# Second feed-forward products added into the expert outputs' accumulator, 256 columns at a time

## The chip, the cores and the metric

The kernel runs on the 8 cores of one Trainium2 chip. Every core does the same program on its own 256 of the 2048 tokens; the cores exchange nothing. The metric is the device time in microseconds of the slowest core, and lower is better.

## What is computed

One transformer block with two parallel branches on the normalized input, both added to the input:

```python
x = L0_attn_x                        # 1 x 2048 x 128
xn = _layernorm(x, axis=-1)
x = x + _L0_attn_ref(xn, ...) + _L0_ffn_ref(xn, ...)
```

The first branch is a block of its own: layer norm, attention of 16 heads over fixed offsets (0 to 32, 48, 64, 96, 128, 192), a gate, an output projection, and then a feed-forward part:

```python
x = x + attn_out
xn2 = _ln(x, ln2_g, ln2_b)
ffn = jax.nn.gelu(xn2 @ fc1_w + fc1_b, approximate=False) @ fc2_w + fc2_b   # 128 -> 512 -> 128
return x + ffn
```

The second branch is a mixture of 8 experts with the best 2 per token; every expert is computed for every token and weighted:

```python
act = (up + 1.0) * glu
down = jnp.einsum('tei,eih->teh', act, down_proj) + down_bias
out = jnp.einsum('teh,te->th', down, w)
```

All is in fp32.

## The kernel before

All work of a core is on 256 columns (tokens), with the 128 channels on the partitions where results leave the kernel; the output is stored transposed, 128 x 256. There are no loops over tiles of tokens beyond the two halves of 128. Each engine has its own instruction stream, written out by hand in order, and the streams meet only at semaphores. PSUM is divided by hand into 8 banks of 512 columns, each with a row of uses.

The end of the program, which the change touches, goes like this.

- TensorE (PE). Bank 7 (`B_ACC`) is an accumulator of 128 x 256: `open_sum` starts it with the experts' bias, the attention's output projection is added, and `experts_out(e)` (matmul on L860) adds one expert's products for all 256 columns. Experts 0 to 4 come ahead of the transposes of the second layer norm's result, expert 5 behind them. Then come the first feed-forward products (L951), one of 256 columns for each of 4 blocks of 128 hidden rows, each into a bank of its own. Experts 6 and 7 follow, and the last sets the semaphore `outs_ps`. Then come the second feed-forward products (L960): for each half `t` of 128 columns, four products, one for each hidden block `f`, into a bank of that half (`B_FC2`, banks 1 and 3), with a semaphore `fc2_ps` for each half. Each matmul in fp32 shows as two PE instructions and two weight loads (PEld) in the trace.
- ScalarE (ACT). After each first product it writes the gelu of a hidden block into `hid` (L479). At the end it issues the store of the first half of `y_t` (L482) when `y_done` reaches 1.
- VectorE (DVE). It ends with three operations: L734 adds the accumulator and the output bias to `base` (input plus normalized input, ready since 16 us) for all 256 columns when `outs_ps` is set; L739 adds, for each half, the bank of that half to `base` and writes `y_t`.
- SyncE (SP). It waits for `y_done` 2, issues the store of the second half (L227), and waits until both stores have landed; this ends the program.
- GpSimd (POOL) makes `act_w` for each expert (L323), the last at 41.7 us, and has no part in the end.

The names that the steps use: `ps` is the PSUM, `fc_sb` in the trace stands for the feed-forward weights, `hid` for the gelu's result, `z`, `x` and `stats` for the second layer norm (L707 to L723).

Of the kernel before, what the change touches and what calls it, by code (L numbers as in the profile page):

```python
# [7 lines left out]
OWN = TOKENS // CORES  # L8
HALO = 256
COLS = HALO + OWN  # L10
TILES, OWN_TILES = COLS // 128, OWN // 128
# [18 lines left out]
FF, EXPERTS, INNER = 512, 8, 128  # L30
FC = FF // 128
# [30 lines left out]
def build(nc, x_own, x_halo, xt, first_consts, w_first, w_gate, late_consts, row, router, gate_up, down, down_bias, fc1, fc2, out_w, out, w_rows):  # L62
    fp32, fp32r = mybir.dt.float32, mybir.dt.float32r
    ALU, ACT, AX = mybir.AluOpType, mybir.ActivationFunctionType, mybir.AxisListType

    with ExitStack() as ctx:
        def sb(name, shape, dt=fp32):
            return ctx.enter_context(nc.sbuf_tensor(name, shape, dt))

        def sem(name):  # L70
            return ctx.enter_context(nc.semaphore(name))
# [12 lines left out]
        down_sb = sb("down_sb", [128, EXPERTS, D])  # L84
        db = sb("db", [EXPERTS, D])
        fc1_sb = sb("fc1_sb", [128, FF])
        fc2_sb = sb("fc2_sb", [128, FC, D])
# [5 lines left out]
        out_bias = sb("out_bias", [128, 1])  # L93
# [20 lines left out]
        base = sb("base", [128, OWN])  # L114
# [37 lines left out]
        act_w = sb("act_w", [128, EXPERTS, OWN])  # L152
# [5 lines left out]
        hid = sb("hid", [128, FC, OWN])  # L158
        y_t = sb("y_t", [128, OWN])
# [3 lines left out]
        def bank(b, c0=0, c1=512):  # L163
            return ps[:, 512 * b + c0:512 * b + c1]
# [2 lines left out]
        B_Z, B_XT, B_Q, B_K, B_GATE = (5, 4), 6, (7, 4), 5, 6  # L167
        B_LOGIT, B_V, B_FAR, B_WT, B_NTOK, B_O = 6, 5, (2, 3), 7, 4, 5
        B_GU, B_ACC = (6, 0, 1, 2, 3), 7
        B_OT, B_ATTN, B_Z2, B_FC1, B_FC2 = 5, 4, (3, 5), (2, 6, 4, 0), (1, 3)  # L170
        sc = [bank(b).rearrange("p (s g w) -> p s g w", s=SC_BLOCKS, g=HG) for b in range(SC_BANKS)]
        LOGITS = bank(B_LOGIT, OWN, OWN + OWN_TILES * EXPERTS)
        V_HEADS = bank(B_V, 0, VBLOCKS * HG * HD).rearrange("p (b n) -> p b n", b=VBLOCKS)
# [6 lines left out]
                 "qm_dve qm_act qtok_done gate_tanh gate_done logit_rd logit_sh logit_exp equal_done greater_done logit_sum rank_done w_done sc_ps near_max near_sh "  # L180
                 "near_exp nmask_done probt_done v_ps v_done far_ps far_ev far_shift far_bias far_prod sfar_sum sfar_done ntok_ps expo_sh expo_done "
                 "far_pv ofar0_done ofar1_done o_sum linv_done lnear_done lfar_done lsum_done o_ps o_done o_tr mix_done attn_ps x1_read stats2 sd2_done rs2_done z2_done z2_tr h2_a "
                 "h2_b fc1_ps hid_done fc2_ps outs_ps sum_done y_done w_tr wt_done w_stored wrep_in0 wrep_in1 gu_ps u_done th_done "
                 "u_clip u_clip_pool gu_act act_done base_done xnb_done").split()
        S = {n: sem(n) for n in names}

        with nc.Block() as block:
# [297 lines left out]
            def _(dve):  # L485
                V = nc.vector
# [33 lines left out]
                for k in (1, 0):  # L520
# [10 lines left out]
                                       op1=ALU.mult).then_inc(S["rs_done"], 1)  # L531
# [50 lines left out]
                def times_gate(e):  # L582
# [4 lines left out]
                    else:  # L587
# [28 lines left out]
                                       op1=ALU.mult).then_inc(S["rank_done"], 1)  # L616
# [63 lines left out]
                def divide(t):  # L680
# [19 lines left out]
                                       op1=ALU.mult).then_inc(S["mix_done"], 1)  # L700
# [9 lines left out]
                for t in range(OWN_TILES):  # L710
                    last = V.bn_stats(stats[:, t, :], x1[:, t, :])
                link(last)
                for t in range(OWN_TILES):
                    last = V.bn_aggr(mv[:, t, :], stats[:, t, :])
# [7 lines left out]
                for t in range(OWN_TILES):  # L722
# [7 lines left out]
                times_gate(7)  # L730

                dve.wait_ge(S["base_done"], 1)
                dve.wait_ge(S["outs_ps"], 1)
                V.scalar_tensor_tensor(out=base[:], in0=bank(B_ACC, 0, OWN), scalar=out_bias[:], in1=base[:], op0=ALU.add,  # L734
                                       op1=ALU.add).then_inc(S["sum_done"], 1)
                dve.wait_ge(S["sum_done"], 1)
                for t in range(OWN_TILES):
                    dve.wait_ge(S["fc2_ps"], t + 1)
                    V.tensor_tensor(y_t[:, 128 * t:128 * t + 128], bank(B_FC2[t], 0, 128), base[:, 128 * t:128 * t + 128],  # L739
                                    ALU.add).then_inc(S["y_done"], 1)  # L740

            @block.tensor
            def _(pe):
                E = nc.tensor
# [17 lines left out]
                for n, k in enumerate((2, 3, 1, 0)):  # L762
                    pe.wait_ge(S["z_done"], n + 1)
                    c0 = 128 * (k % 2)
                    last = E.transpose(bank(B_Z[k // 2], c0, c0 + 128), z[:, k, :], ident)
# [16 lines left out]
                for t in range(OWN_TILES):  # L782
                    last = E.transpose(bank(B_XT, 128 * t, 128 * t + 128), xn[:, t, :], ident)
# [73 lines left out]

                def experts_out(e):
                    pe.wait_ge(S["act_done"], e + 1)
                    return E.matmul(bank(B_ACC, 0, OWN), down_sb[:, e, :], act_w[:, e, :], start=False,  # L860
                                    stop=(e == EXPERTS - 1), skip_group_check=True)

                def weights_to_rows():
                    pe.wait_ge(S["w_done"], 1)
# [59 lines left out]
                for n, t in enumerate((1, 0)):  # L924
                    pe.wait_ge(S["o_done"], n + 1)
                    last = E.transpose(bank(B_OT, 128 * t, 128 * t + 128), o[:, t, :], ident)
# [6 lines left out]
                for t in range(OWN_TILES):  # L933
                    last = E.matmul(bank(B_ATTN, 128 * t, 128 * t + 128), mix_t[:, 128 * t:128 * t + 128], outw[:], start=True,
                                    stop=True)
                last.then_inc(S["attn_ps"], 1)
                E.matmul(bank(B_ACC, 0, OWN), outw[:], mix_t[:], start=False, stop=False, skip_group_check=True)
                for e in range(5):
                    experts_out(e)

                pe.wait_ge(S["z2_done"], OWN_TILES)
                for t in range(OWN_TILES):
                    E.transpose(bank(B_Z2[t], 0, 128), z2[:, t, :], ident).then_inc(S["z2_tr"], 1)
                experts_out(5)
                pe.wait_ge(S["h2_a"], 1)
                pe.wait_ge(S["h2_b"], 1)
# [3 lines left out]
                for f in range(FC):  # L950
                    E.matmul(bank(B_FC1[f], 0, OWN), fc1_sb[:, 128 * f:128 * f + 128], h2_t[:],  # L951
                             start=True, stop=True).then_inc(S["fc1_ps"], 1)
                for e in range(6, EXPERTS):
                    last = experts_out(e)
                last.then_inc(S["outs_ps"], 1)
                pe.wait_ge(S["fc2_in"], 16)
                for t in range(OWN_TILES):
                    for f in range(FC):
                        pe.wait_ge(S["hid_done"], f + 1)
                        last = E.matmul(bank(B_FC2[t], 0, 128), fc2_sb[:, f, :], hid[:, f, 128 * t:128 * t + 128],  # L960
                                        start=(f == 0), stop=(f == FC - 1))
                    last.then_inc(S["fc2_ps"], 1)

# [78 lines left out]
```

## Time and profile before

| | us |
|---|---|
| median of 3 runs | 48.43 |
| lowest and highest of them | 48.26 and 49.23 |
| the profiled execution, its own time | 48.99 |
| span of its slowest core, first to last instruction | 47.1 |
| spans of its 8 cores | 44.8 to 47.1 |

The profiled execution lies above the median; the span leaves out 48.99 - 47.1 = 1.89 us around the instructions. All rows below are of core 0, the slowest of that execution, where no other is named, and times in them count from the start of its span. "idle before" in a row is time in which the engine had nothing to do ahead of that instruction, with what ended it. A row that stands for several instructions gives the stretch from the first's start to the last's end. Matmul starts are recorded and their ends are modelled.

### The profile page before, as it was taken

Reading aid. Unit: us, or ns where it says so; the run is one execution under the profiler, and the core shown is the slowest. Engines: PE = TensorE matmul, PEld = TensorE weight load, DVE = VectorE, ACT = ScalarE, POOL = GpSimd, SP = SyncE. Lnnn points to the kernel's source line nnn. Section 1 sums busy time; section 2 is a strip of 40 time slices with the busy share of each in tenths; the row PEclk is TensorE's granted clock in tenths of the full one; section 3 lists DMA queues with packets and bytes.
Section 4 is the critical chain, followed back from the end, with each engine's and each line's share of the span. In section 5 each row is a group of like instructions: output and inputs, shape, how many; then the busy total and the mean of one; then the engine's idle time right before and its main releaser. Section 6 shows DMA issues by size and latency. Waiting matters only on the chain.

```text
span 47.1 us, 1045 instructions; the slowest of 8 cores (44.8 to 47.1 us)
## 1 busy us (share of the span) xinstructions
PE 39.8 (85%) x363; PEld 28.4 (60%) x363; DVE 32.0 (68%) x91; ACT 28.9 (61%) x62; POOL 26.1 (55%) x47
## 2 busy tenths in 40 slices
PE   0999895729999999996899999999999837999900
PEld 0333144319788859692898798678792404889800
DVE  2005974994440499899899789999999999603220
ACT  0560409999907945939962569997798395392000
POOL 1990009289738980309998839980969755340000
PEclk9999999999755899999999999999999999999999
DMA  0399499979995098910000299500000000000011
GB/s 0 50 301 115 121 260 189 153 184 414 406 377 195 12 210 245 270 46 14 0 7 7 70 275 327 230 10 0 0 0 0 7 0 0 0 0 14 0 56 56
DMA packets 3654, 5.44 MB, mean 115 GB/s; under 512 B 560, under 2 KB 2752, under 8 KB 3648
## 3 DMA queue, kind: packets, MB, share of 16 engines
q1 hardware_dynamic: 3184, 5.02, 39.6%
q10 hardware_dynamic: 432, 0.34, 2.5%
q8 instruction: 3, 0.05, 0.4%
q14 instruction: 3, 0.02, 0.2%
q0 software_dynamic: 32, 0.00, 0.0%
HBM read 4.31 MB, written 0.14 MB: 94 GB/s over the span
## 4 chain that ended last, share of the span: by engine, by line
PE 58%; DMA 12%; DVE 9%; ACT 7%; issue 4%; POOL 2%; SPq 1%; ACTq 0%
PE ps L847 14%; DMA wa<-in_w_first 12%; PE ps L813 9%; PE ps L888 8%; PE ps L792 7%; PE ps L951 4%; PE ps L960 4%; ACT vbd L438 3%; DVE th L589 3%; PE ps L860 3%; DVE z L723 2%; PE ps L747 2%; PE ps L830 2%; POOL bias_row L261 2%; PE ps L803 1%
## 5 line engine op out<-in xcount | busy, mean ns | idle before, releaser
L323 POOL TENSOR_TENSOR act_w<-th,w_rep 128x256 f32<-128x256 f32 x8 | 6.2, 786 | 3.7 <-DVE th L589 3.7
L847 PE MATMUL ps<-xn_t,gu 128*128 128x256 f32 x32 | 8.1, 392 | 0.0
L847 PEld LDWEIGHTS ps<-xn_t,gu 128*128 128x128 f32 x32 | 5.7, 189 | 1.0 <-ACT up L430 0.3
L752 PE MATMUL ps<-warm 128*128 128x512 bf16 x12 | 5.0, 587 | 1.2 <-DVE warm L497 1.2
L430 ACT ACTIVATE up<-ps,up_bias 128x256 f32<-128x256 f32 x8 | 3.8, 479 | 2.1 <-PE ps L847 2.1
L860 PE MATMUL ps<-act_w,down_sb 128*128 128x256 f32 x16 | 4.7, 399 | 0.3 <-POOL act_w L323 0.2
L813 PE MATMUL ps<-kbd,qm 128*128 128x256 f32 x16 | 4.6, 436 | 0.0
L563 DVE TENSOR_REDUCE nmax<-ps 128x8 f32<-128x512 f32 x4 | 2.7, 682 | 2.7 <-PE ps L813 2.6
L888 PE MATMUL ps<-vbd,prob_t 128*32 128x36 f32 x128 | 3.9, 199 | 0.5 <-ACT vbd L438 0.5
L589 DVE SCALAR_TENSOR_TENSOR th<-th,up 128x256 f32<-128x256 f32 x8 | 4.1, 546 | 0.1
L888 PEld LDWEIGHTS ps<-vbd,prob_t 128*32 128x32 f32 x128 | 3.7, 112 | 0.8 <-ACT vbd L438 0.8
L813 PEld LDWEIGHTS ps<-kbd,qm 128*128 128x128 f32 x16 | 3.7, 236 | 0.7
L305 POOL TENSOR_TENSOR prod<-q_tok,kvf 128x640 f32<-128x640 f32 x2 | 3.1, 1546 | 1.2 <-DMA kvf<-kvf 1.2
L860 PEld LDWEIGHTS ps<-act_w,down_sb 128*128 128x128 f32 x16 | 2.7, 189 | 1.7 <-POOL act_w L323 1.5
L424 ACT ACTIVATE th<-ps,wa 128x256 f32<-128x256 f32 x8 | 3.6, 477 | 0.0
L752 PEld LDWEIGHTS ps<-warm 128*128 128x128 bf16 x12 | 1.5, 134 | 3.5 <-issue 1.7
L792 PE MATMUL ps<-wa,h_t 128*128 128x256 f32 x8 | 3.2, 540 | 0.0
L419 ACT ACTIVATE prob<-prob 128x512 f32<-128x512 f32 x4 | 2.4, 626 | 1.2 <-DVE prob L568 1.1
L574 DVE STREAM_TRANSPOSE prob_t<-prob 128x512 f32<-128x512 f32 x4 | 2.8, 702 | 0.2 <-ACT prob L419 0.2
L568 DVE TENSOR_TENSOR prob<-ps,nmax 128x512 f32<-128x512 f32 x4 | 2.7, 677 | 0.0
L509 DVE BATCH_NORM_STATS2 stats<-xo 128x6 f32<-128x128 f32 x2 | 0.5, 284 | 2.9 <-DMA xo<-in_x_own 2.9
L338 POOL TENSOR_SCALAR up<-up 128x256 f32<-128x256 f32 x2 | 2.1, 1066 | 0.4 <-ACT up L430 0.4
(143 smaller groups left out, 84.5 us busy)
## 6 DMA issues: line engine op xcount, KB each, us to landing
gu<-in_gate_up SPq DMA_DIRECT2D x2, 512.0 KB, 8.9
w_rep<-w_rows SPq DMA_DIRECT2D x2, 512.0 KB, 5.1
kvf<-kvf SPq DMA_DIRECT2D x3, 192.0 KB, 3.0
down_sb<-in_down SPq DMA_DIRECT2D x1, 512.0 KB, 10.0
fc_sb<-in_fc SPq DMA_DIRECT2D x2, 256.0 KB, 7.2
wa<-in_w_first SPq DMA_DIRECT2D x1, 211.0 KB, 5.8
cl<-in_late_consts SPq DMA_DIRECT2D x1, 196.0 KB, 5.7
xo<-in_x_own SPq DMA_DIRECT2D x1, 192.0 KB, 3.3
```

The source lines that it names most:

```text
L305: P.tensor_tensor(heads_prod[:, t], q_tok[:, t, :].rearrange("p (h d) -> p h d", d=HD).unsqueeze(1).to_broadcast([128, NFAR, HEADS, HD]), ...
L323: P.tensor_tensor(act_w[:, e, :], th[:, e, :], w_rep[:, e, :], ALU.mult).then_inc(S["act_done"], 1)
L424: A.activation(th[:, e, :], bank(B_GU[e % len(B_GU)], 0, OWN), ACT.Gelu_apprx_sigmoid, bias=col(C_GU + 2 * e)).then_inc(S["th_done"], 1)
L430: A.activation(up[:, e, :], bank(B_GU[e % len(B_GU)], OWN, 2 * OWN), ACT.Identity, bias=up_bias[:, e:e + 1]).then_inc(S["u_done"], 1)
L574: V.transpose(prob_t[:, SC_BLOCKS * b:SC_BLOCKS * b + SC_BLOCKS].rearrange("p s g w -> p (s g w)"), prob[:, b, :]).then_inc(S["probt_done" ...
L589: V.scalar_tensor_tensor(out=th[:, e, :], in0=th[:, e, :], scalar=TOP, in1=up[:, e, :], op0=ALU.min, op1=ALU.mult).then_inc(S["gu_act"], 1)
L752: last = E.matmul(bank(b), warm[:, 0:128], warm[:], start=True, stop=True, skip_group_check=True)
L792: last = E.matmul(bank(B_FAR[p], 2 * D * i, 2 * D * i + 2 * D), h_t[:, 128 * k:128 * k + 128], wa[:, D:3 * D], start=False, stop=True, ski ...
L813: last = E.matmul(sc[b][:, i].rearrange("p g w -> p (g w)"), qm[:, s].rearrange("p j r -> p (j r)"), kbd[:, :, BLOCK * s:BLOCK * s + WINDO ...
L847: last = E.matmul(bank(B_GU[e % len(B_GU)], OWN * half, OWN * half + OWN), gu[:, e, INNER * half:INNER * half + INNER], xn_t[:], start=Tru ...
L860: return E.matmul(bank(B_ACC, 0, OWN), down_sb[:, e, :], act_w[:, e, :], start=False, stop=(e == EXPERTS - 1), skip_group_check=True)
L888: last = E.matmul(O_NEAR[32 * g:32 * g + 32, t, VB * hg:VB * hg + VB], prob_t[:, s, hg, BLOCK * half:BLOCK * half + BLOCK], vbd[:, s + hal ...
```

## The change

The second feed-forward products no longer have banks of their own. For each hidden block one matmul of 256 columns adds into the accumulator, behind the last expert, and one semaphore (`sum_ps`) is set at the end. The accumulator then holds the sum of the attention's projection, the experts and the feed-forward part. VectorE's addition of the accumulator to `base` goes; its last two operations each take the accumulator's half, add the bias and `base`, and write `y_t`. The stores are as before. The core of the diff:

```diff
@@ -730,14 +730,11 @@
                 dve.wait_ge(S["base_done"], 1)
-                dve.wait_ge(S["outs_ps"], 1)
-                V.scalar_tensor_tensor(out=base[:], in0=bank(B_ACC, 0, OWN), scalar=out_bias[:], in1=base[:], op0=ALU.add,
-                                       op1=ALU.add).then_inc(S["sum_done"], 1)
-                dve.wait_ge(S["sum_done"], 1)
+                dve.wait_ge(S["sum_ps"], 1)
                 for t in range(OWN_TILES):
-                    dve.wait_ge(S["fc2_ps"], t + 1)
-                    V.tensor_tensor(y_t[:, 128 * t:128 * t + 128], bank(B_FC2[t], 0, 128), base[:, 128 * t:128 * t + 128],
-                                    ALU.add).then_inc(S["y_done"], 1)
+                    V.scalar_tensor_tensor(out=y_t[:, 128 * t:128 * t + 128], in0=bank(B_ACC, 128 * t, 128 * t + 128),
+                                           scalar=out_bias[:], in1=base[:, 128 * t:128 * t + 128], op0=ALU.add,
+                                           op1=ALU.add).then_inc(S["y_done"], 1)
@@ -857,8 +854,8 @@
                 def experts_out(e):
                     pe.wait_ge(S["act_done"], e + 1)
-                    return E.matmul(bank(B_ACC, 0, OWN), down_sb[:, e, :], act_w[:, e, :], start=False,
-                                    stop=(e == EXPERTS - 1), skip_group_check=True)
+                    E.matmul(bank(B_ACC, 0, OWN), down_sb[:, e, :], act_w[:, e, :], start=False, stop=False,
+                             skip_group_check=True)
@@ -951,15 +948,13 @@
                 for e in range(6, EXPERTS):
-                    last = experts_out(e)
-                last.then_inc(S["outs_ps"], 1)
+                    experts_out(e)
                 pe.wait_ge(S["fc2_in"], 16)
-                for t in range(OWN_TILES):
-                    for f in range(FC):
-                        pe.wait_ge(S["hid_done"], f + 1)
-                        last = E.matmul(bank(B_FC2[t], 0, 128), fc2_sb[:, f, :], hid[:, f, 128 * t:128 * t + 128],
-                                        start=(f == 0), stop=(f == FC - 1))
-                    last.then_inc(S["fc2_ps"], 1)
+                for f in range(FC):
+                    pe.wait_ge(S["hid_done"], f + 1)
+                    last = E.matmul(bank(B_ACC, 0, OWN), fc2_sb[:, f, :], hid[:, f, :], start=False, stop=(f == FC - 1),
+                                    skip_group_check=True)
+                last.then_inc(S["sum_ps"], 1)
```

## Rows read from the trace of the kernel before

**Rows 1.** The view of all cores: span and mean granted TensorE clock.

```profile
core 0: 47.1 us, clock 0.964
...
core 6: 46.3 us, clock 0.961
```

**Rows 2.** The page: the chain that ended last, shares of the span.

```profile
PE 58%; DMA 12%; DVE 9%; ACT 7%; issue 4%; POOL 2%; SPq 1%; ACTq 0%
```

**Rows 3.** The chain in order of time, its end: start us, length us, what.

```profile
42.13 0.86 PE ps L860 x4
42.99 1.80 PE ps L960 x16
...
44.81 0.29 DVE y_t L739
```

**Rows 4.** The timeline: start, length (us), engine, line, operation, tiles, count, idle before.

```profile
36.50 0.49 DVE L711 BATCH_NORM_STATS2 stats<-x 128x6 f32<-128x128 f32 x2
...
40.16 1.97 PE L951 MATMUL ps<-h_t,fc_sb 128*128 128x256 f32 x8 [0.16 <-issue]
...
40.87 1.77 ACT L479 ACTIVATE hid<-ps,wa 128x256 f32<-128x256 f32 x4 [0.81 <-PE ps L951]
...
41.96 1.03 PE L860 MATMUL ps<-act_w,down_sb 128*128 128x256 f32 x4
...
42.83 1.95 PE L960 MATMUL ps<-hid,fc_sb 128*128 128x128 f32 x16
43.11 0.48 DVE L734 SCALAR_TENSOR_TENSOR base<-ps,out_bias,base 128x256 f32<-128x256 f32 x1 [2.22 <-PE ps L860]
43.99 0.29 DVE L739 TENSOR_TENSOR y_t<-ps,base 128x128 f32<-128x128 f32 x1 [0.40 <-PE ps L960]
44.31 0.35 ACTq L482 DMA_DIRECT2D y<-y_t  x1
44.81 0.29 DVE L739 TENSOR_TENSOR y_t<-ps,base 128x128 f32<-128x128 f32 x1 [0.53 <-PE ps L960]
45.13 0.34 SPq L227 DMA_DIRECT2D y<-y_t  x1
```

**Rows 5.** Instructions of three lines: ns of one (least, median, most), first and last start.

```profile
L960 PE MATMUL ps<-hid,fc_sb x16: 272/275/275, 42.8 to 44.5; 128*128 128x128 f32 x16
...
L951 PE MATMUL ps<-h_t,fc_sb x8: 379/379/454, 40.2 to 41.7; 128*128 128x256 f32 x8
...
L860 PE MATMUL ps<-act_w,down_sb x16: 379/379/483, 34.8 to 42.6; 128*128 128x256 f32 x16
```

**Rows 6.** VectorE's groups from 34 us on: count, busy us, mean ns, idle before.

```profile
L739 DVE TENSOR_TENSOR y_t<-ps,base 128x128 f32<-128x128 f32 x2 | 0.6, 292 | 0.9 <-PE ps L960 0.9
L711 DVE BATCH_NORM_STATS2 stats<-x 128x6 f32<-128x128 f32 x2 | 0.5, 286 | 0.0
L734 DVE SCALAR_TENSOR_TENSOR base<-ps,out_bias,base 128x256 f32<-128x256 f32 x1 | 0.5, 484 | 2.2 <-PE ps L860 2.2
...
L707 DVE TENSOR_TENSOR x<-ps,xn_b 128x256 f32<-128x256 f32 x1 | 0.4, 409 | 0.0
```

**Rows 7.** Stretches of the end: the last two columns are DMA share and GB/s.

```profile
45.10:45.50 0.40, 0.00 (x0) 0.00 (x0) 0.00 (x1) 0.00 (x0) 0.00 (x0) 1.00 0.57 164
45.50:45.90 0.40, 0.00 (x0) 0.00 (x0) 0.00 (x0) 0.00 (x0) 0.00 (x0) 1.00 0.00 0
45.90:46.30 0.40, 0.00 (x0) 0.00 (x0) 0.00 (x0) 0.00 (x0) 0.00 (x0) 1.00 0.57 164
```

**Rows 8.** DMA issues: count, KB of each, median us from issue to landing.

```profile
kvf<-kvf SPq DMA_DIRECT2D x1, 64.0 KB, 2.5
y<-y_t ACTq DMA_DIRECT2D x1, 64.0 KB, 1.6
y<-y_t SPq DMA_DIRECT2D x1, 64.0 KB, 1.6
```

More of the change, by code:

```diff
@@ L169, in build @@
         B_GU, B_ACC = (6, 0, 1, 2, 3), 7
-        B_OT, B_ATTN, B_Z2, B_FC1, B_FC2 = 5, 4, (3, 5), (2, 6, 4, 0), (1, 3)
+        B_OT, B_ATTN, B_Z2, B_FC1 = 5, 4, (3, 5), (2, 6, 4, 0)
         sc = [bank(b).rearrange("p (s g w) -> p s g w", s=SC_BLOCKS, g=HG) for b in range(SC_BANKS)]
@@ L182, in build @@
                  "far_pv ofar0_done ofar1_done o_sum linv_done lnear_done lfar_done lsum_done o_ps o_done o_tr mix_done attn_ps x1_read stats2 sd2_done rs2_done z2_done z2_tr h2_a "
-                 "h2_b fc1_ps hid_done fc2_ps outs_ps sum_done y_done w_tr wt_done w_stored wrep_in0 wrep_in1 gu_ps u_done th_done "
+                 "h2_b fc1_ps hid_done sum_ps y_done w_tr wt_done w_stored wrep_in0 wrep_in1 gu_ps u_done th_done "
                  "u_clip u_clip_pool gu_act act_done base_done xnb_done").split()
```

## The prediction

> **What bounds the kernel now.** I read the cores first [rows 1]. The slowest spans 47.1 us, and it is one of two whose mean clock fell under 0.97; the other such core spans 46.3. What ends late is therefore decided core by core and mostly early, while the change touches only the last 5 us. So the question is how far this tail moves, and it moves on every core alike.
>
> The page's chain [rows 2] gives PE 58% of the span. That share is a mean over stages, so I went on to the chain in order of time [rows 3]. Its last stretch is PE without a gap: first feed-forward products to 42.13 us, the last two experts to 42.99, second feed-forward products to 44.79, then one VectorE addition. In the timeline [rows 4] the reader is to see four things.
> - The gelus (`hid`, L479) end at 40.87 + 1.77 = 42.64, before PE starts the second products at 42.83. PE never waits for them.
> - VectorE sits idle before each of its last three operations, always for PE (2.22, 0.40 and 0.53 us). The base sum (L734, 43.11 to 43.59) runs beside the second products and costs nothing.
> - The first half of `y_t` is finished at 43.99 + 0.29 = 44.28, while PE still works on the second. Its store leaves ScalarE's queue at 44.31.
> - The second half starts at 44.81, right behind PE, and ends at 45.10. Its store leaves SyncE at 45.13 and ends the span at 47.1, 1.97 us later.
>
> So the time is set by PE's end, one VectorE operation on 128 columns, and one store.
>
> **Part 1, second products on 256 columns.** Sixteen PE instructions of 128 columns become eight of 256. From [rows 4] and the durations in [rows 5]: the sixteen start every (1.95 - 0.275) / 15 = 0.112 us; the four expert instructions on 256 columns, whose form the new ones take, start every (1.03 - 0.379) / 3 = 0.217 us; the first products give (1.97 - 0.379) / 7 = 0.227. PE's cost goes with the columns: twice the width, 1.9 to 2.0 times the spacing. With the first start unchanged at 42.83, the last new one starts at 42.83 + 7 x 0.217 = 44.35 and ends at 44.35 + 0.379 = 44.73, against 42.83 + 1.95 = 44.78 now. Gain 0.05 us; by 0.227 it would be a loss of 0.02. I take the gain, since the expert rows have the same accumulator. Halving the weight loads gains nothing more: they already lie beside the products. Adding into the accumulator is priced in too: the expert rows do just that, one behind the other.
>
> The Trainium skill speaks otherwise (TensorE: Matmul & The Clock Gate, Back-to-back issue gap): in a stream of weight loads and matmuls the spacing is set by both, so that 128 columns cost 81 ns and 512 only 131 in its measurement. By that, widening would be nearly free, and halving the count would pay: the sum below would fall by 0.75 us, worked out as rival 3. The rows of this kernel don't agree: 0.217 beside 0.112.
>
> **Part 2, the hidden work that goes.** The base sum of 0.484 us goes with its semaphore and VectorE's wait for it. It lay under VectorE's idle time, so this saves nothing. The loop over feed-forward blocks moves outside, so that a late gelu would hold up less; none is late, so again nothing. Nobody else queues behind the new wait for `sum_ps`: VectorE has only the two final operations left.
>
> **Part 3, the cover that goes.** Now both halves wait for the last product, so both final operations stand behind PE instead of one. The new operation (accumulator + bias + base, 128 columns) isn't in the trace. The nearest row is L734 [rows 6]: the same operation and sources on 256 columns, 0.484. The additions on 256 and 128 columns (L707, L739) differ by 0.409 - 0.292 = 0.117, so I take 0.484 - 0.117 = 0.367. Bounds: 0.292, the plain addition that it replaces, and 0.484, the whole width. Two operations in a row overlap a little: the pair L711 takes 0.49 in all [rows 4] with 0.286 each [rows 6], so the second starts 2 x 0.286 - 0.49 = 0.08 early. I take that for the new pair: 2 x 0.367 - 0.08 = 0.654, between 2 x 0.292 - 0.08 = 0.50 and 2 x 0.484 = 0.97.
>
> VectorE starts 44.81 - 44.78 = 0.03 behind PE now; L734 started 43.11 - (41.96 + 1.03) = 0.12 behind. With 0.03 the pair runs from 44.76 to 45.41, against 45.10 now: **+0.31 us**. The lower bound is 44.76 + 0.50 = 45.26, +0.16. The upper one, with 0.227 spacing and 0.12, starts at 44.80 + 0.12 = 44.92 and ends at 45.89, +0.79.
>
> **Part 4, the stores.** SyncE's goes out 0.03 behind the pair, at 45.44. ScalarE's goes out behind the first operation, at 44.76 + 0.367 + 0.03 = 45.16 instead of 44.31. No store is added, but they are issued 0.28 us apart instead of 0.82. Each now has the DMA engines to itself: two bursts inside 0.4 us each, 0.57 busy, with 0.4 us of nothing between them [rows 7]. Each works 0.4 x 0.57 = 0.23 us of all engines. Starting 0.28 apart, bursts of up to 0.4 us overlap by up to 0.12, so the last store loses 0 to 0.12. I take 0.05. Far upper bound: a 64 KB move among others of its kind took 2.5 us to land instead of 1.6 [rows 8], +0.9.
>
> That row and those bursts decide the size. Beside them, the Trainium skill (DMA: Bandwidth & Descriptors, Issuing engines are not separate DMA queues) says that transfers from different issuing engines interleave on the same 16 DMA engines. The two queues of this kernel then give no protection, which speaks against the change; no row here shows the two stores at once.
>
> **The sum.** +0.31 + 0.05 = +0.36 us. The profiled execution took 48.99 us with its 47.1 span, so it would take 49.35, with a span of about 47.5. The median shown is 48.43, 0.56 below that execution: 48.43 + 0.36 = **48.8 us**. That is 0.7%. About 2% is what a measurement of this kernel can tell from no change: the runs shown differ by 0.97 us.
>
> **The rivals.**
> 1. *No shift to speak of.* The new operation costs what the plain addition does (0.292) and the bursts pass beside each other: +0.16, 48.6 us. For it: the addition and the new form both read one PSUM and one SBUF operand. Against it: on 256 columns the one took 0.484 and the other 0.409. Chance 0.18.
> 2. *The stores collide (the other side, slower).* L482 and L227 are in flight together; if the last lands like the shared 64 KB moves, 0.9 later, the sum is 0.31 + 0.9 = +1.21, 49.6 us. It counts as slower once the landing loses 0.97 - 0.31 = 0.66 us. For it: the bursts lose their gap [rows 7, 8]. Against it: both together are 2 x 0.23 = 0.46 us of work, so full sharing can't cost more than about 0.23 unless landing itself slows, and those 64 KB moves were SBUF to SBUF, several in flight. Chance 0.08.
> 3. *Wide products at the narrow spacing.* If the weight loads set the pace, eight instructions at 0.112 end 8 x 0.112 = 0.90 earlier, all but the 0.10 by which one lasts longer: -0.80 instead of -0.05, so the sum is +0.36 - 0.75 = -0.39, 48.0 us. This is what the skill's rule on spacing would do here. Against it: the expert and first-product rows at 0.217 and 0.227 [rows 4, 5], each with one weight load per product. Chance 0.03.
> 4. *An end on another core decides.* A fall of the clock on the slowest core costs or gives back up to 47.1 - 46.3 = 0.8 us between executions [rows 1], whatever the tail does: 48.0 to 49.6. Chance 0.06.
>
> **How the numbers follow.** My forecast (+0.2 to +0.8, worked out with its bounds) has 0.65, rival 1 has 0.18, 2 has 0.08, 3 has 0.03, 4 has 0.06. The forecast's own range is 48.6 to 49.2. To hold 8 in 10 over executions it takes in rival 1 laid on the lowest run shown, 48.26, rounded down to 48.2, and at the top the forecast's bound, 48.43 + 0.79 = 49.22, with a little of the stores' sharing: 49.3. The boundaries of 2% are 47.46 and 49.40. Slower: rival 2 and a small part of the forecast and of rival 4, 0.10. Faster: only rivals 3 and 4 together would reach 47.46, and with what no row shows I leave it 0.03. Same: 0.87.
>
> **What the changed profile would show.**
> - Eight second products starting every 0.217 us, over within 0.05 us of 1.95 after the first: part 1. A spacing near 0.112 would prove rival 3.
> - Both final operations behind PE, 0.367 each and 0.65 together, no earlier one: part 3. About 0.29 each is rival 1.
> - The two stores 0.28 us apart, with one merged DMA burst; SyncE's issue still 1.97 to 2.1 us ahead of the end: part 4. Over 2.6 us is rival 2.
> - From SyncE's issue back to the start of the first products the tail is 45.44 - 40.16 = 5.28 us, 0.31 more than the 45.13 - 40.16 = 4.97 now. That interval is the same on every core and frees the verdict from the clocks. If it did not grow, the forecast is wrong.

## The result, and the profile after

The changed kernel takes 50.16 us (49.73 to 50.84, 4 runs) against 48.53 (48.26 to 49.23, 4 runs) of the kernel before beside it. The ratio is **1.0325 [1.0219, 1.0431]**: slower, by 1.6 us where 0.36 was forecast. Ratios, and spans where they are compared, come from undisturbed executions, in which no group of cores was slowed as a whole; medians of the time are over all executions. The profiled execution of the changed kernel took 49.73 us.

The cores come first, as before [rows 1]:

```profile
core 1: 45.1 us, clock 1.000
core 2: 45.9 us, clock 1.000
core 3: 46.8 us, clock 1.000
...
core 5: 46.8 us, clock 1.000
core 6: 46.8 us, clock 0.964
```

The slowest span is 46.8 us, shorter than the 47.1 of the profile before, and yet the execution took 0.74 us longer. The time around the span is 49.73 - 46.8 = 2.93 us; it was 48.99 - 47.1 = 1.89. So the first thing to read is not in the span at all. In 81 executions of the kernel before that ran beside the experiments, the time around the slowest span is 1.74 to 1.93 us in every one. In the four of the changed kernel it is 1.74, 2.51, 2.82 and 2.93; the 1.74 belongs to the longest execution, whose slowest core spans 49.1 us at a clock of 0.930.

Inside the span the tail is nearly the one forecast. The timeline of core 5 after the change, in the columns of [rows 4]:

```profile
39.25 1.97 PE L948 MATMUL ps<-h_t,fc_sb 128*128 128x256 f32 x8 [0.16 <-issue]
39.96 1.77 ACT L479 ACTIVATE hid<-ps,wa 128x256 f32<-128x256 f32 x4 [0.81 <-PE ps L948]
...
41.05 1.03 PE L857 MATMUL ps<-act_w,down_sb 128*128 128x256 f32 x4
...
41.92 1.89 PE L955 MATMUL ps<-hid,fc_sb 128*128 128x256 f32 x8
43.93 0.61 DVE L735 SCALAR_TENSOR_TENSOR y_t<-ps,out_bias,base 128x128 f32<-128x128 f32 x2 [3.95 <-PE ps L955]
44.31 0.35 ACTq L482 DMA_DIRECT2D y<-y_t  x1
44.56 0.34 SPq L227 DMA_DIRECT2D y<-y_t  x1
```

The instructions of two lines on core 6, in the columns of [rows 5]:

```profile
L735 DVE SCALAR_TENSOR_TENSOR y_t<-ps,out_bias,base x2: 343/347/351, 44.2 to 44.5; 128x128 f32<-128x128 f32 x2
...
L955 PE MATMUL ps<-hid,fc_sb x8: 379/379/380, 42.2 to 43.7; 128*128 128x256 f32 x8
```

From the first products' start to SyncE's issue it is 44.56 - 39.25 = 5.31 us, and 5.31 on all eight cores; before it was 4.97 [rows 4]. That is +0.34.

On core 5 of the kernel before, the DMA view of 41.8 to 42.8 us (40 slices of 25 ns; a transfer's bytes stand in the slice in which it starts, and the last figure is its duration as a share of 16 engines' time in the window):

```profile
GB/s 0 0 655 0 0 0 0 0 0 0 0 0 0 0 0 0 0 0 0 0 0 0 0 0 0 0 0 0 0 0 0 0 0 0 0 0 0 0 0 0
...
q8 instruction: 1, 0.02, 5.6%
```

It starts at 41.8 + 2 x 0.025 = 41.85 us, as the second products begin, and takes 5.6% x 16 x 1.0 = 0.90 us: it is over before the stores. On the same core of the changed kernel nothing moves from 41 to 43.5 us:

```profile
DMA packets 0, 0.00 MB, mean 0 GB/s; under 512 B 0, under 2 KB 0, under 8 KB 0
```

There it starts behind the end of the span, at 48.67 us. The changed kernel's core 5, 48.6 to 50.0 us, slices of 35 ns:

```profile
GB/s 0 0 468 0 0 0 0 0 0 0 0 0 0 0 0 0 0 0 0 0 0 0 0 0 0 0 0 0 0 0 0 0 0 0 0 0 0 0 0 0
...
q8 instruction: 1, 0.02, 5.8%
```

It takes 5.8% x 16 x 1.4 = 1.30 us and lands at 49.97, counted from the core's first instruction. The whole execution's time is 0.24 less than that, so the two do not count from the same moment; what matters below is that this difference stays the same. After the change it is early on cores 1, 2 and 6 (39.3 to 42.1 us), behind the span's end on 4, 5 and 7 (46.9 to 48.7), and on core 3 at 44.2 us, in the flight of the stores. On core 0 the trace shows none.

Core 3, from 44.0 to 46.8 us: slices of 70 ns, the transfer in the fourth, SyncE's store behind it.

```profile
GB/s 0 0 0 234 0 0 29 183 256 256 198 300 264 183 66 29 7 7 7 7 0 7 22 7 15 15 15 0 0 0 0 0 0 0 0 0 0 0 0 0
...
q8 instruction: 1, 0.02, 2.0%
...
y<-y_t SPq DMA_DIRECT2D x1, 64.0 KB, 2.5
```

Its store lands 2.5 us after the issue instead of 1.6 [rows 8], and its span ends 8.24 us behind the start of the first products; on the other cores that is 7.27 to 7.55, before 6.91 to 7.01. So core 3, among the early starters at 38.58, ended with the slowest.

Two parts make up the 1.6 us. The slowest span rose from 46.75 us (median of 42 executions beside the experiments) to 47.3 (of three), +0.6: the tail's 0.34, and for the rest probably the later landings on some cores. The time around it rose from 1.82 to 2.82, +1.0; with the three of the second run below it is +0.9.

### The profile page after: what moved, and what is told of

It is laid out like the page before. It is cut to its first block, busy times and chain, and to the rows that moved or that the text cites. A ratio compares the mean times of both kernels' runs of the same rounds, so it can differ in the third digit from the quotient of the medians.

```text
span 46.8 us, 1027 instructions; the slowest of 8 cores (45.1 to 46.8 us)
## 1 busy us (share of the span) xinstructions
PE 38.9 (83%) x355; PEld 27.1 (58%) x355; DVE 32.2 (69%) x90; ACT 28.9 (62%) x62; POOL 26.2 (56%) x47
## 3 DMA queue, kind: packets, MB, share of 16 engines
q1 hardware_dynamic: 3184, 5.02, 39.3%
## 4 chain that ended last, share of the span: by engine, by line
PE 32%; DVE 26%; issue 10%; DMA 8%; SPq 7%; POOL 5%; ACT 5%; DVEq 1%; POOLq 0%; ACTq 0%
PE ps L749 10%; DMA kvf<-kvf 8%; PE ps L789 5%; SPq L212 4%; PE ps L948 4%; DVE sfar L633 4%; PE ps L955 4%; POOL prod L305 3%; DVE th L589 3%; PE ps L857 3%; SPq L214 3%; DVE ofar L671 3%; DVE z L723 2%; PE ps L844 2%; DVE prod L651 2%
## 5 line engine op out<-in xcount | busy, mean ns | idle before, releaser
L810 PE MATMUL ps<-kbd,qm 128*128 128x256 f32 x16 | 3.8, 379 | 0.0
L735 DVE SCALAR_TENSOR_TENSOR y_t<-ps,out_bias,base 128x128 f32<-128x128 f32 x2 | 0.6, 346 | 4.0 <-PE ps L955 4.0
L810 PEld LDWEIGHTS ps<-kbd,qm 128*128 128x128 f32 x16 | 3.0, 190 | 0.4
L633 DVE TENSOR_REDUCE sfar<-prod 128x80 f32<-128x720 f32 x2 | 1.8, 902 | 1.4 <-POOL prod L305 1.0
L579 DVE TENSOR_SCALAR up<-up 128x256 f32<-128x256 f32 x6 | 2.4, 417 | 0.0
```

The costliest lines, as they stand in the source:

```text
L633: V.tensor_reduce(sfar[:, t], prod[:, t], AX.X, ALU.add).then_inc(S["sfar_sum"], 1)
L810: last = E.matmul(sc[b][:, i].rearrange("p g w -> p (g w)"), qm[:, s].rearrange("p j r -> p (j r)"), kbd[:, :, BLOCK * s:BLOCK * s + WINDO ...
```

## The experiments

The theory after this profile: the change takes 16 instructions (8 weight loads, 8 matmuls, and with them four of the eight waits for `hid_done`) from TensorE's stream behind the first products, and with that the last instruction transfer is asked for later, on some cores so late that the execution has to wait for it. The rivals: the tail alone grew and the rest is chance; the closing additions or the accumulator's bank cost more than they show; VectorE's stream, which lost one instruction too, is the one that matters.

**The changed kernel once more.** No edit.

> The changed kernel once more, unaltered. Its profile shows a tail 0.34 us longer on every core (from the first products' start to SyncE's store: 5.31 us instead of 4.97), while the median grew by 1.6 us. The gap between an execution's time and its slowest span was 1.89 us before (48.99 - 47.1) and 2.93 us after (49.73 - 46.8). Theory A (a late instruction transfer): the last 16 KB transfer of the queue named instruction starts 41 to 43 us into the span on all eight cores before, and on five of eight cores after only at 44 to 49 us or outside the record, partly after the last instruction of the program; what waits for it lies behind the span. Then the repeat is slow again, about 50.1 us against 48.5, with a gap near 2.9 us in most executions. Rival B (chance between executions): the repeat comes to 48.9, the tail's 0.35 us and no more.

1.0269 [1.0209, 1.0329], 49.97 us against 48.63. The time around the span is 1.79, 1.82, 1.96, 2.63, 2.87 and 2.92 us. It is no chance of four runs, and it changes from one execution to the next. In the profiled one (1.79) core 0 had the transfer at 44.71 us, in its stores' flight: SyncE's store lands 3.0 us after its issue, and the span ends 8.76 us behind the first products' start. So there the loss lies in the span. Core 7 has it early (41.2), core 6 at 47.8, behind its span, and cores 1 to 5 show none.

**Narrow products into the accumulator.** The changed kernel, with sixteen instructions of 128 columns again; one semaphore and the final operations as changed.

```diff
-                for f in range(FC):
-                    pe.wait_ge(S["hid_done"], f + 1)
-                    last = E.matmul(bank(B_ACC, 0, OWN), fc2_sb[:, f, :], hid[:, f, :], ...)
+                for t in range(OWN_TILES):
+                    for f in range(FC):
+                        pe.wait_ge(S["hid_done"], f + 1)
+                        last = E.matmul(bank(B_ACC, 128 * t, 128 * t + 128), fc2_sb[:, f, :],
+                                        hid[:, f, 128 * t:128 * t + 128], ...)
```

> The changed kernel, but the second products again as sixteen TensorE instructions of 128 columns, still into the accumulator, still one semaphore at the end and the same two final operations. TensorE's instruction count is that of the kernel before, VectorE's that of the changed one. The tail should be 0.05 us longer than the changed kernel's, 0.4 longer than before. Theory A with TensorE's stream as the late one: all last 16 KB instruction transfers are back at 41 to 43 us, the time falls to 48.5 + 0.4 = 48.9. Theory C (the two stores close together, or the two operations behind the last product, cost the 1.6 us at the very end): 50.2, as slow as the changed kernel. Theory D (VectorE's shorter stream is the cause): 50.2 as well, with late transfers.

1.0098 [1.0055, 1.0141]: +0.48 us, and the time around the span is 1.79 to 1.91 in 8 executions. All eight cores have the transfer at 40.7 to 42.7 us. Core 5, 41.8 to 43.0 us (slices of 30 ns), so at 41.9:

```profile
GB/s 0 0 0 546 0 0 0 0 0 0 0 0 0 0 0 0 0 0 0 0 0 0 0 0 0 0 0 0 0 0 0 0 0 0 0 0 0 0 0 0
...
q8 instruction: 1, 0.02, 5.1%
```

And its timeline:

```profile
41.82 1.95 PE L956 MATMUL ps<-hid,fc_sb 128*128 128x128 f32 x16
43.88 0.61 DVE L735 SCALAR_TENSOR_TENSOR y_t<-ps,out_bias,base 128x128 f32<-128x128 f32 x2 [4.00 <-PE ps L956]
```

Everything of the change but the wide products costs 0.48 us, near the 0.36 that the forecast gave the whole: accumulator, bias and final pair are not what costs the rest.

**Wide products in a bank of their own.** The kernel before with eight instructions of 256 columns; base sum and plain additions kept; the additions (not shown) read the halves of that bank.

```diff
-                for t in range(OWN_TILES):
-                    for f in range(FC):
-                        ...
-                    last.then_inc(S["fc2_ps"], 1)
+                for f in range(FC):
+                    pe.wait_ge(S["hid_done"], f + 1)
+                    last = E.matmul(bank(B_FC2[0], 0, OWN), fc2_sb[:, f, :], hid[:, f, :],
+                                    start=(f == 0), stop=(f == FC - 1))
+                last.then_inc(S["fc2_ps"], 1)
```

> The kernel before with the wide second products alone: eight TensorE instructions of 256 columns into a bank of their own, the base sum under them kept, two plain additions behind the last product. TensorE's count is that of the changed kernel, VectorE's that of before. By the rows of the two profiles the tail grows by 0.5 (pair of additions, 0.29 each) - 0.29 - 0.05 = 0.16 to 0.2 us: 48.7 if the tail is all. Theory A with TensorE's stream: late transfers on several cores and about 1 us more, 49.7. Theory D (VectorE's stream): 48.7, no late transfers. Theory C (stores close together): they are 0.23 us apart here, so about 49.8, without late transfers.

1.0265 [1.0189, 1.0342], and 2.29 to 2.97 us around the span in 6 executions. The loss is that of the whole change, with neither the accumulator nor the new form on VectorE. Six of eight cores have the transfer at 48.3 us or later. On core 4 the pair of plain additions and the transfer; first the timeline, then the DMA view of 49.2 to 50.6 us (slices of 35 ns):

```profile
42.78 1.89 PE L959 MATMUL ps<-hid,fc_sb 128*128 128x256 f32 x8
...
44.78 0.49 DVE L739 TENSOR_TENSOR y_t<-ps,base 128x128 f32<-128x128 f32 x2 [1.23 <-PE ps L959]
```

```profile
GB/s 0 0 468 0 0 0 0 0 0 0 0 0 0 0 0 0 0 0 0 0 0 0 0 0 0 0 0 0 0 0 0 0 0 0 0 0 0 0 0 0
...
q8 instruction: 1, 0.02, 5.7%
```

**Eight tiny matmuls where TensorE idles**, in the changed kernel, ahead of the second layer norm's transposes: 16 instructions again, 0.34 us of work that nobody waits for.

```diff
+                pe.wait_ge(S["u_done"], EXPERTS)
+                pe.wait_ge(S["th_done"], EXPERTS)
+                for _ in range(8):
+                    E.matmul(bank(1, 0, 8), warm[:, 0:128], warm[:, 0:8], start=True, stop=True, skip_group_check=True)
                 pe.wait_ge(S["z2_done"], OWN_TILES)
```

> The changed kernel with eight more matmuls of 8 columns on constant zeros (sixteen TensorE instructions), placed where TensorE waits 1 us for the second layer norm, so they should cost nothing in the span; their result goes to a free bank and isn't used. Theory A with TensorE's stream: the last 16 KB transfer comes back inside the span on all cores, now before the first products since the added instructions stand ahead of them, and the time falls to 48.5 + 0.35 = 48.9. Theories C and D: 50.1 as the changed kernel. If the added matmuls delayed the transposes behind them, the span would show it as a later start of the first products.

49.36 us against 48.63 by the medians; 1.77 to 2.04 around the span. The transfer is early on four cores (37.8 to 40.5 us) and at 47.6 to 47.9 on the other four. There it costs nothing: the time, 48.88, is the slowest span's 47.08 and 1.80. The last landing is core 0's; its DMA view of 47.4 to 49.0 us (slices of 40 ns):

```profile
GB/s 0 0 0 0 410 0 0 0 0 0 0 0 0 0 0 0 0 0 0 0 0 0 0 0 0 0 0 0 0 0 0 0 0 0 0 0 0 0 0 0
...
q8 instruction: 1, 0.02, 5.4%
```

It starts at 47.56, takes 5.4% x 16 x 1.6 = 1.38 us and lands at 48.94, 1.0 earlier than in the changed kernel; less 0.24 that is 48.70, below the time. Late by itself is no loss.

**The same eight behind the last product**, in the changed kernel.

```diff
                 last.then_inc(S["sum_ps"], 1)
+                for _ in range(8):
+                    E.matmul(bank(1, 0, 8), warm[:, 0:128], warm[:, 0:8], start=True, stop=True, skip_group_check=True)
```

> The changed kernel with eight matmuls of 8 columns on constant zeros (sixteen TensorE instructions) behind the last second product, where nothing waits for them; their result goes to a free bank and isn't used. TensorE's instruction count is that of the kernel before, and everything ahead of the end stands as in the changed kernel. Theory A (TensorE's shorter stream lets the last instruction transfer come late and be waited for behind the span): the gap between time and slowest span falls from 2.5 to 2.9 us to the 1.8 of before, and only the tail's 0.35 us is left: 48.6 + 0.35 = 48.95, ratio 1.007. Rival C (what the changed end itself does, in VectorE or the stores): as the changed kernel, 50.0, ratio 1.027. Rival E (the place of the sixteen instructions matters, ahead of the first products as in the kernel padded there, which came to 49.4): about 50.

1.0014 [0.9965, 1.0063]; 1.77 to 1.90 us around the span in 12 executions; all transfers at 40.4 to 42.5 us. The slow part of the change is gone, by instructions that compute nothing that is used and stand behind the last product. The tail is still the changed one: core 7 has SyncE's issue 45.20 - 39.89 = 5.31 us behind the first products. Its timeline:

```profile
39.89 1.96 PE L948 MATMUL ps<-h_t,fc_sb 128*128 128x256 f32 x8 [0.16 <-issue]
...
44.28 0.34 PE L959 MATMUL ps<-warm 128*128 128x8 bf16 x8
44.56 0.61 DVE L735 SCALAR_TENSOR_TENSOR y_t<-ps,out_bias,base 128x128 f32<-128x128 f32 x2 [3.94 <-PE ps L955]
...
45.20 0.34 SPq L227 DMA_DIRECT2D y<-y_t  x1
```

Its DMA view of 42.4 to 43.6 us (slices of 30 ns): the transfer at 42.5.

```profile
GB/s 0 0 0 546 0 0 0 0 0 0 0 0 0 0 0 0 0 0 0 0 0 0 0 0 0 0 0 0 0 0 0 0 0 0 0 0 0 0 0 0
...
q8 instruction: 1, 0.02, 5.6%
```

The tail's 0.34 us alone would be 0.7%, just above the interval. The mean span over all cores is 46.44 against 46.18, so 0.26 of it can be seen; the starts of the tails scatter by more.

**Eight tiny operations on VectorE instead**, at the start of its stream.

```diff
                 V.memset(warm[:], 0.0).then_inc(S["warm_done"], 1)
+                for n in range(8):
+                    V.memset(pad[:, n:n + 1], 0.0)
```

> The changed kernel with eight tiny VectorE clears of a scratch column, while VectorE waits for its first input; nothing reads them. VectorE's stream is then longer than before's, TensorE's as short as the changed kernel's. Theory A with TensorE's stream: no help, 50.0, ratio 1.027, gap 2.5 to 2.9 us. Theory D (the total of instructions, or VectorE's stream): 48.95.

1.0264 [1.0171, 1.0357], 1.75 to 2.99 us around the span; all eight transfers behind their cores' spans (47.1 to 49.4 us). What the operations did move is another instruction queue's, q14: its first two transfers inside the span start at 21.5 to 24.0 and 23.9 to 27.8 us before, here at 18.4 to 20.4 and 21.6 to 23.5. VectorE's stream is not the one. Core 3, 49.2 to 50.8 us, slices of 40 ns:

```profile
GB/s 0 0 0 0 0 410 0 0 0 0 0 0 0 0 0 0 0 0 0 0 0 0 0 0 0 0 0 0 0 0 0 0 0 0 0 0 0 0 0 0
...
q8 instruction: 1, 0.02, 5.4%
```

**The kernel before with the eight behind its last product** (the same lines, another bank).

> The kernel before with the same eight small matmuls behind its last second product. Theory A, with a gap of 1.75 to 1.93 us already at its least: no change, 48.6, ratio 1.00, gap 1.8. If a longer stream could bring the gap still lower, the time would fall below 48.4, and a version better than before would be found; if only one count is good and every other is worse, it would rise towards 50.

0.9939 [0.9886, 0.9993], 48.85 us against 48.90; 1.74 to 1.91 around the span, transfers at 41.1 to 42.5. The instructions themselves cost nothing. No mechanism is seen for a gain of 0.6%, and no version of this study is shown to be better than the kernel before.

**Half of them:** four tiny matmuls behind the last product of the changed kernel.

> The changed kernel with four small matmuls (eight TensorE instructions) behind the last product, half of what was taken away. Theory A as a threshold in TensorE's count: either the whole gap is gone (48.95) or it stands (50.0); in between, about 49.4, if the loss goes with the count or if some cores lie on one side and some on the other, since the slowest core sets the time and one late core is enough, I expect 49.4 to 50.

1.0148 [1.0071, 1.0226]; 1.81, 1.98, 1.98, 2.10, 2.40 and 3.04 us around the span; late on cores 1, 2, 5 and 6, early on the other four. With half the instructions the ratio lies between that of none (1.0325 and 1.0269) and that of all (1.0014). How many cores come back can't be read from one execution: without any, three were early in one profile and one in the other, where five show none. Core 5, 49.2 to 50.8 us, slices of 40 ns:

```profile
GB/s 0 0 410 0 0 0 0 0 0 0 0 0 0 0 0 0 0 0 0 0 0 0 0 0 0 0 0 0 0 0 0 0 0 0 0 0 0 0 0 0
...
q8 instruction: 1, 0.02, 5.5%
```

**Wide products in their own bank, with the eight behind them.**

> The kernel with the wide second products in a bank of their own (1.0265 of before, gap 2.3 to 3.0 us) with eight small matmuls on constant zeros behind the last product, so that TensorE's count is that of before. Theory A: the gap falls to 1.75 to 1.9 us in every execution, all last instruction transfers start at 40 to 43 us, and the tail's 0.2 us is what is left: 48.8 to 48.9 beside a before of 48.6, ratio 1.004. Rival: the loss of that kernel has a cause of its own (its stores, its bank): 1.026 again.

1.0074 [1.0027, 1.0122]; 1.74 to 1.88 around the span in 13 executions, all transfers at 40.9 to 43.8 us. It is the second pair of kernels (1.0265 without) in which 16 idle instructions bring the transfer and the time back together. What is left is some 0.36 us at 48.6. SyncE's issue, 5.18 us behind the first products instead of 4.97, is 0.21 of it; on four cores the second store also lands in 1.9 to 2.0 us instead of 1.6.

**Sixteen instructions fewer, but earlier.** Twice the kernel before with its second products as they were: without the first four experts' products, and without four of the attention's products. Those four end the first of two groups in the trace, which has 56 instructions instead of 64, at about 21.5 to 24.5 us, core by core; the 25 to 28 of the expectation is the time of the second group.

```diff
-                for e in range(5):
+                for e in range(4, 5):
                     experts_out(e)
```

> The kernel before, with the second products and the end untouched, but without the accumulator's products of experts 0 to 3: four matmuls, sixteen TensorE instructions, are left out, so that the output lacks these experts. TensorE waits around them for the activations, so that the chain to the end shouldn't shorten by more than some tenths. Theory A in its plainest form (the count of TensorE's instructions alone): less work and yet slower, the last transfer late on several cores, gap 2.3 to 2.9 us, 49.3 to 49.7, ratio 1.015 to 1.025. Rival (the changed end is needed for the loss): 48.3 to 48.6 with a gap of 1.8, ratio 1.00 or a little under.

51.46 us against 49.02 by the medians, slower for a reason of its own. The cores:

```profile
core 0: 47.7 us, clock 0.928
...
core 7: 47.9 us, clock 0.964
```

TensorE idles in the place of those products (on core 0 it is busy 0.47 of the 3 us from 33), and the mean granted clock is 0.928 to 0.964 on all 8 cores (a mean of stretches at 2.4 GHz and at 1.2; on core 0 it is 0.50 from 36 to 39 us). The first products took 3.70 us instead of 1.97 on core 0, and the second products began at 43.3 to 45.0 us. As a price it tells nothing. The transfers were early on all cores (41.8 to 43.0 us), with 1.77 to 1.93 around the span.

```diff
-                            for half in range(2):
+                            for half in range(1 if s == 3 else 2):
```

> The kernel before with four small matmuls (sixteen TensorE instructions, some 0.24 us) left out at 25 to 28 us: the second halves of the near attention values of one block of 32 tokens, so that the output lacks them. All else, the last 15 us above all, is the kernel before. It is the mirror of the changed kernel padded at 9 us, where the total alone was restored and the loss went (1.0157 of before, gap 1.75 to 1.9). Theory A1 (the count of TensorE's instructions from the program's start decides when the last 16 KB instruction transfer is asked for): less work and yet slower, late transfers on several cores, gap 2.3 to 2.9 us, 49.3 to 49.7 beside a before of 48.5. Theory A2 (the changed end is needed): 48.2 to 48.5, gap 1.8. The kernel without four experts' products spoke for A2, but on a clock of 0.93, which this one shouldn't have.

1.0092 [1.0036, 1.0148], while the median is 48.36 us against 48.68: no clear difference. 1.74 to 1.92 around the span in 12 executions, all transfers at 40.4 to 42.2 us. So the loss does not follow from the length of TensorE's whole stream.

**The eight early**, in the changed kernel at 8.5 us, ahead of a wait for the bias.

```diff
+                for _ in range(8):
+                    E.matmul(bank(2, 0, 8), warm[:, 0:128], warm[:, 0:8], start=True, stop=True, skip_group_check=True)
                 pe.wait_ge(S["bias_done"], 1)
```

> The changed kernel with the same eight small matmuls on constant zeros far ahead of the end, at 8.5 to 9.4 us, where TensorE waits 0.7 to 0.85 us for the bias row and eight of them need 0.34. TensorE's total is that of before, the stretch from the first products to the end is the changed kernel's. The kernel without four experts' products had sixteen instructions fewer and still early transfers on all cores, and the one padded ahead of the first products late ones on four of eight. Theory A1 (the total decides): all transfers early, gap 1.8, 48.6 + 0.35 = 48.95. Theory A2 (the count between the first products and the end decides): late transfers, gap 2.3 to 2.9, 49.9. A mixture of cores would show that neither alone decides.

1.0157 [1.0104, 1.0210], 49.26 us against 48.45, and 1.75 to 1.90 around the span: no wait behind it. The last transfer is at 34.4 to 35.4 us on all cores. Core 0, 34 to 37 us (slices of 75 ns), at 34 + 17 x 0.075 = 35.3; the other entry is the queue q14, which the pads leave near where it was (36.0 here, 36.7 on this core before):

```profile
GB/s 0 0 0 0 0 0 0 0 0 0 0 0 0 0 0 0 0 218 0 0 0 0 0 0 0 0 0 109 0 0 0 0 0 0 0 0 0 0 0 0
...
q8 instruction: 1, 0.02, 2.6%
q14 instruction: 1, 0.01, 0.9%
```

Instructions on TensorE move q8's transfers. The loss that is left lies in the span: the tail, and first products that begin at 39.41 us on average over the cores instead of 38.90. The place of the pads is not the reason: TensorE still idles 0.67 to 0.79 us behind them on all eight cores, and the bias product begins at 9.53 us on average against 9.61. Why the first products are later isn't shown; in the changed kernel's two profiles they begin at 38.80 and 39.34.

**What the end waits for.** In four profiled executions the time is 0.2 us and more above the slowest span and 1.8 us. In each, start (first slice) and duration of the core whose transfer comes last, from the DMA views above:

| kernel | starts | takes | lands | time of the execution | slowest span + 1.8 |
|---|---|---|---|---|---|
| changed, core 5 | 48.67 | 5.8% x 16 x 1.4 = 1.30 | 49.97 | 49.73 | 48.6 |
| own bank, core 4 | 49.27 | 5.7% x 16 x 1.4 = 1.28 | 50.55 | 50.31 | 49.3 |
| VectorE pads, core 3 | 49.40 | 5.4% x 16 x 1.6 = 1.38 | 50.78 | 50.55 | 50.3 |
| half the pads, core 5 | 49.28 | 5.5% x 16 x 1.6 = 1.41 | 50.69 | 50.44 | 49.2 |

The time is the landing less 0.23 to 0.25 us, four times. Where all transfers land early, it is the slowest span and 1.8. So the time is the later of the two. That the end waits for the transfer is read from this constant difference, and from the pads that bring both back; no row shows the wait itself.

The late transfers also have a pattern. In the 14 profiles together, with 112 cores, the last one starts at least 1.3 us before ScalarE's store issue on 77, 0.29 to 0.32 us behind the start of SyncE's issue on three, and 0.90 to 1.93 us behind the core's own last instruction on 26; six show none. Nothing lies in between. So a late one isn't shifted a little: it comes at one of two places at the end. For the 26 this suggests, without showing it, that something behind the kernel's own last instructions asks for it.

## Why the prediction was wrong

**The sum failed.** It reads "The profiled execution took 48.99 us with its 47.1 span" and adds +0.36, so it took the 1.89 us around the span as given: a term put at no change without a reason. That term is +1.0 us in the median. What stood behind it was in the trace before: a time and a span that differ, and an instruction transfer 2.6 us behind the first products' start. The prediction did not ask where that transfer would stand with 16 instructions fewer. The Trainium skill (Runtime: NRT & Kernel Launch, Instruction fetch mechanics) says that each engine's instructions are fetched in blocks of 16 KiB while the current one executes, and that crossing a boundary is "mostly hidden". The 16 KB are what the trace shows; hidden holds for the kernel before (landed by 44.2 us on every core), and not for the changed one, where it goes with 1.0 us more behind the span.

- **Part 1** held: (1.89 - 0.379) / 7 = 0.216 us of spacing for 0.217, and PE's stretch is 0.06 shorter for 0.05. Rival 3 falls with it: by 128 columns the spacing is still 0.112 (the narrow run's 1.95 for sixteen), by 256 it is 0.216. The figures behind that rival (the Trainium skill, TensorE: Matmul & The Clock Gate, Back-to-back issue gap: 81 ns at 128 columns, 131 at 512) are not met by these products, whose spacing nearly doubles from 128 to 256.
- **Part 2**, the base sum at nothing: the run in its own bank keeps it, and loses 1.0265 where the changed kernel beside it loses 1.0269. But what went with the sixteen instructions was not nothing.
- **Part 3** was right in its mechanism. The pair takes 0.61 us for 0.654 (347 ns each for 367); it starts 0.12 us behind PE (41.92 + 1.89 = 43.81, then 43.93) for 0.03, the value that the upper bound had. The errors nearly cancel, which is luck: +0.34 for +0.31 up to SyncE's issue.
- **Part 4** was mis-sized on some cores. The stores are 0.25 us apart for 0.28, and on the cores without a transfer among them they land in 1.6 to 1.8 us for 1.6: up to 0.2 more, where the near bound was 0.12. On core 3 (and core 0 of the second run) an instruction transfer falls in between, and the landing takes 2.5 (and 3.0): the far bound of 0.9 and more, with another cause.
- **Rival 1** falls: the new form takes 0.347, not 0.29. **Rival 2** has the right side and by luck nearly its number (+1.21 of the 1.6), but its mechanism is the smaller part: two stores alone don't slow each other by 0.9, and most of the loss lies behind the span. **Rival 4** names no part of it: the clock of core 5, whose transfer ended the execution, was 1.000. Its 0.8 us is no price of the clock either, as the two cores that it compares were both low (0.964 and 0.961 [rows 1]).

The range's top of 49.3 lies below all four runs. The prediction had no case in which the execution ends on something other than the last store.

**What stays open:** what decides when the transfer is asked for, and what asks for it behind the end. The loss is there in all kernels in which the stretch behind the first products has 16 TensorE instructions fewer and nothing instead (the changed one twice, own bank, VectorE pads; in part with half the pads), and in none where they were made up, at the start, the middle or the end (ahead of the transposes, four cores still had it late); in the two where they are missing only before that stretch it is not. Neither the total nor the end alone explains that. Also open is what the missing records on some cores stand for. Closing each half of the accumulator on its own semaphore, with the two halves' work apart, wasn't tried.

## What to carry to other kernels

Subtract the slowest span from the execution's time first, for both kernels: if that remainder moves, no row inside the span explains that part. Look where the last instruction transfer of the busiest engine stands before shortening that engine's stream near the end. Here it was hidden when it landed before the last stores, and cost time in their flight or when it landed later than the execution would have ended without it. A few idle instructions behind the last product are a cheap way to tell (here 16 of them took 2.5 to 3% back). And an operation that comes to stand behind the last product costs its whole length less what overlaps, here 0.3 us, however much hidden work goes in exchange.

## What the runs showed of the hardware

- With a late last instruction transfer the execution's time follows its landing: landing - 0.24 us in four executions. Otherwise it is the slowest span + 1.74 to 1.93 us, as in all 81 executions of the kernel before; in its one profile all transfers are early.
- One 16 KB instruction transfer in the flight of two 64 KB stores goes with a landing of 2.5, 2.7 and 3.0 us instead of 1.6, on the three cores that have it (the changed kernel, own bank, the second run).
- 16 TensorE instructions fewer near the end, of some 700, move that transfer by up to 7 us, on some cores and in some executions only; the same number fewer ahead of the first products (two kernels) leaves it at 40.4 to 43.0 us. Made up at 8.5 us, they bring it 5.5 to 7.5 us ahead of the kernel before's.
